# Sorted expert rows: register numbers four at a time, one transfer a block, routing a step earlier, four identity matmuls ahead of each group

### What is the reference?

```python
h = tok(x)                                   # window of 9, softmax weights
h = h + attn(layernorm(h), q_weight)         # sigmoid(q x^T) x, per sequence
xn = layernorm(h)
probs = softmax(xn @ gate_w + gate_b)
top_probs, top_idx = top_k(probs, 2); top_probs /= sum(top_probs)
hidden = silu(xn @ w1[e]) * (xn @ w2[e])     # e: the token's two experts
out = h + sum over the two of top_probs * (hidden @ w3[e])
```

### Which lines change?

It does five things. Registers are loaded by a call that takes four numbers and has no check of their bounds in the run; TensorE loads a group's four expert numbers once, behind the `hidden` of the group before, and uses them in `hidden` and `project`, where it loaded each number by itself in both. A block is read back by one transfer of 68 columns, not by one of 68 and one of 64; the high part is copied from the 64 partitions alone, and the low part is written to the other 64. Four matmuls of the identity by itself stand ahead of each group's weights; their output is overwritten. The routing of a sequence follows its logits in the same step, and its ranks and rows are placed earlier in the next one.

```diff
@@ -49,6 +49,7 @@
 PP, PJ = 112, TOK // 112
 PARTS = (0, 14, 27, 40, 53)
 EACH = 10
+WARM = 4
 BIG = 3.0e38
 assert NBLK % GRP == 0 and PP * PJ == TOK
 
@@ -179,7 +180,7 @@
 
 
     place[0] = a_base
-    xin = [at(f"xin{k}", [BLK, GRP, C + XR]) for k in range(LOADS)]
+    xin = [at(f"xin{k}", [BLK, GRP, XR]) for k in range(LOADS)]
     xg = [at(f"xg{k}", [128, GRP * BLK], F32R) for k in range(2)]
     sil = [at(f"sil{k}", [BLK, GRP, HID]) for k in range(2)]
     prod = [at(f"prod{k}", [BLK, GRP, HID]) for k in range(2)]
@@ -308,9 +309,12 @@
 
 
         sp.wait_ge(total_ready, 1)
-        for e in range(E):
-            end = sp.value_load(total_i[0:1, e:e + 1], min_val=e * CAP, max_val=e * CAP + TOK)
-            sp.dma_start(x_d[bass.ds(end, BLK), :], pad[:, e, :]).then_inc(pads_stored, 16)
+        for e in range(0, E, 4):
+            _, ends = nc.values_load_multi_w_load_instructions(
+                total_i[0:1, e:e + 4], engines=[mybir.EngineType.SP], min_val=0, max_val=E * CAP - BLK,
+                skip_runtime_bounds_check_because="an expert has at most TOK rows of its CAP")
+            for j in range(4):
+                sp.dma_start(x_d[bass.ds(ends[j], BLK), :], pad[:, e + j, :]).then_inc(pads_stored, 16)
         sp.wait_ge(h2_stored, NB * 32)
         sp.dma_start(h2[:], h2_d.rearrange("(p j) c -> p j c", j=PJ)).then_inc(h2_loaded, 16)
         sp.wait_ge(table_ready, 1)
@@ -321,12 +325,12 @@
             if g >= LOADS:
                 sp.wait_ge(xg_ps, g - LOADS + 1)
                 sp.wait_ge(share_ready, g - LOADS + 1)
+            _, starts_at = nc.values_load_multi_w_load_instructions(
+                first_i[0:1, g * GRP:(g + 1) * GRP], engines=[mybir.EngineType.SP], min_val=0,
+                max_val=E * CAP + (SPARE - 1) * BLK, skip_runtime_bounds_check_because="the table's blocks lie in x_d")
             for j in range(GRP):
-                i = g * GRP + j
-                at_row = sp.value_load(first_i[0:1, i:i + 1], min_val=0, max_val=E * CAP + (SPARE - 1) * BLK)
-                rows = x_d[bass.ds(at_row, BLK), :]
-                sp.dma_start(xin[g % LOADS][:, j, C:C + XR], rows).then_inc(xb_loaded[g % LOADS], 16)
-                sp.dma_start(xin[g % LOADS][:, j, 0:C], rows[:, 0:C]).then_inc(xb_loaded[g % LOADS], 16)
+                sp.dma_start(xin[g % LOADS][:, j, :], x_d[bass.ds(starts_at[j], BLK), :]
+                             ).then_inc(xb_loaded[g % LOADS], 16)
 
         for k in range(STORES):
             sp.wait_ge(y_stored[k], len(range(k, NG, STORES)) * GRP * 16)
@@ -603,7 +607,7 @@
             act.wait_ge(xg_ps, g + 1)
             if g >= 2:
                 act.wait_ge(h_ready, g - 1)
-            act.copy(xg[g % 2][:], ps[:, 0, :]).then_inc(xhi_sb, 1)
+            act.copy(xg[g % 2][0:C, :], ps[0:C, 0, :]).then_inc(xhi_sb, 1)
 
         def silus(g):
             act.wait_ge(h_ready, g + 1)
@@ -790,9 +794,9 @@
         def back(b):
             pe.wait_ge(o_sb, b + 1)
             if b >= 1:
-                pe.wait_ge(gate_sb, b - 1)
+                pe.wait_ge(h2_ready, b)
             if b >= 2:
-                pe.wait_ge(rank_sb, b - 2)
+                pe.wait_ge(rank_sb, b - 1)
             for t in range(NT):
                 last = nc.tensor.transpose(ps[0:TW, 7, t * C:(t + 1) * C], o_t[:, t * TW:(t + 1) * TW],
                                            ident[0:C, 0:C])
@@ -822,7 +826,6 @@
 
         def ranks(b):
 
-            pe.wait_ge(h2_ready, min(b + 3, NB))
             pe.wait_ge(gate_sb, b + 1)
             pe.wait_ge(chosen_ready, b + 1)
             nc.tensor.matmul(ps[0:TW, 7, 256:256 + NT * E], ltri[:], chosen[:].rearrange("q t e -> q (t e)"),
@@ -840,11 +843,13 @@
             if here:
                 values(b, par, 0)
                 scores(b, par, 2)
-            if tail:
-                back(b - 1)
+            if 0 <= b - 3 < NB:
+                ranks(b - 3)
             if here:
                 values(b, par, 1)
                 scores(b, par, 3)
+            if tail:
+                back(b - 1)
             if b == 0:
                 pe.wait_ge(h_sb, NPAIR)
             if b + 1 < NB:
@@ -852,18 +857,16 @@
             if here:
                 values(b, par, 2)
                 scores(b, par, 4)
+            if lag:
+                gates(b - 2)
+            if here:
                 values(b, par, 3)
                 scores(b, par, 5)
-            if 0 <= b - 3 < NB:
-                ranks(b - 3)
             if b + 1 < NB:
                 query(b + 1, 1 - par)
             if here:
                 values(b, par, 4)
                 scores(b, par, 6)
-            if lag:
-                gates(b - 2)
-            if here:
                 values(b, par, 5)
                 values(b, par, 6)
 
@@ -892,22 +895,27 @@
             last.then_inc(table_ps, 1)
 
         def x_in(g):
-            pe.wait_ge(xb_loaded[g % LOADS], (g // LOADS + 1) * GRP * 32)
+            pe.wait_ge(xb_loaded[g % LOADS], (g // LOADS + 1) * GRP * 16)
             if g:
                 pe.wait_ge(xlo_sb, g)
             for j in range(GRP):
-                last = nc.tensor.transpose(ps[:, 0, j * BLK:(j + 1) * BLK], xin[g % LOADS][:, j, 0:2 * C], ident[:])
+                last = nc.tensor.transpose(ps[0:C, 0, j * BLK:(j + 1) * BLK], xin[g % LOADS][:, j, 0:C], ident[:])
             last.then_inc(xg_ps, 1)
 
-        def expert_of(i):
-            return pe.value_load(expert_i[0:1, i:i + 1], min_val=0, max_val=E - 1)
+        def experts_of(g):
+            _, e = nc.values_load_multi_w_load_instructions(
+                expert_i[0:1, g * GRP:(g + 1) * GRP], engines=[mybir.EngineType.PE], min_val=0, max_val=E - 1,
+                skip_runtime_bounds_check_because="the table holds the numbers of experts")
+            return e
 
         def hidden(g):
             pe.wait_ge(xlo_sb, g + 1)
             if g >= 2:
                 pe.wait_ge(prod_done, g - 1)
+            for _ in range(WARM):
+                nc.tensor.matmul(ps[:, 2 + 2 * (g % 2), 0:128], ident[:], ident[:], start=True, stop=True)
             for j in range(GRP):
-                e = expert_of(g * GRP + j)
+                e = chosen_by[g][j]
                 into = ps[:, 2 + 2 * (g % 2) + j // 2, (j % 2) * 2 * HID:(j % 2 + 1) * 2 * HID]
                 x_j = xg[g % 2][:, j * BLK:(j + 1) * BLK]
                 for w in (w_hi, w_lo):
@@ -938,9 +946,12 @@
         pe.wait_ge(w_split, 1)
         x_in(0)
         pe.wait_ge(table_ready, 1)
+        chosen_by = {0: experts_of(0)}
         for g in range(NG + 2):
             if g < NG:
                 hidden(g)
+            if g + 1 < NG:
+                chosen_by[g + 1] = experts_of(g + 1)
             if g + 1 < NG:
                 x_in(g + 1)
             if 0 <= g - 1 < NG:
@@ -1202,30 +1213,34 @@
             nc.vector.sem_inc(slots_ready, 1)
 
         def step(b):
-            par, tail, late = b % 2, 0 <= b - 1 < NB, 0 <= b - 3 < NB
+            par, tail, lag, late = b % 2, 0 <= b - 1 < NB, 0 <= b - 2 < NB, 0 <= b - 3 < NB
             if tail:
                 attended(b - 1)
+            if b == 1:
+                var_a(2)
+                normed_a(2)
             if late:
-                for part in range(0, 6):
-                    route(b - 3, part)
+                choose(b - 3)
+                place_rows(b - 3)
             if tail:
                 residual(b - 1)
-            if late:
-                for part in range(6, 11):
-                    route(b - 3, part)
-                choose(b - 3)
             if b + 1 < NB:
                 key_lo(b + 1, 1 - par)
+            if b == 1:
+                var_a(NPAIR - 1)
             if tail:
                 variance(b - 1)
-            if late:
-                place_rows(b - 3)
+            if lag:
+                logits(b - 2)
+                for part in range(0, 3):
+                    route(b - 2, part)
             if b + 1 < NB:
                 query_lo(b + 1, 1 - par)
             if tail:
                 normed(b - 1)
-            if 0 <= b - 2 < NB:
-                logits(b - 2)
+            if lag:
+                for part in range(3, 11):
+                    route(b - 2, part)
 
         def w_low(k):
             dve.wait_ge(act_const, 2 + k)
...
@@ -1282,8 +1293,7 @@
 
         def x_low(g):
             dve.wait_ge(xhi_sb, g + 1)
-            low = xg[g % 2][C:128, :]
-            tt(low, ps[C:128, 0, :], low.bitcast(F32), ALU.subtract).then_inc(xlo_sb, 1)
+            tt(xg[g % 2][C:128, :], ps[0:C, 0, :], xg[g % 2][0:C, :].bitcast(F32), ALU.subtract).then_inc(xlo_sb, 1)
 
         def products(g):
             dve.wait_ge(sil_done, g + 1)
@@ -1296,8 +1306,8 @@
 
         def shares(g):
 
-            meta = xin[g % LOADS][:, :, 2 * C:C + XR].rearrange("q j r -> q r j")
-            dve.wait_ge(xb_loaded[g % LOADS], (g // LOADS + 1) * GRP * 32)
+            meta = xin[g % LOADS][:, :, C:XR].rearrange("q j r -> q r j")
```

(2 more changed lines are left out.)

### Where does the old version spend its time?

How to read it: one execution, slowest core, us unless ns; L and a number is a source line. 1 busy time by engine, 2 the same in 40 slices (tenths; PEclk the granted TensorE clock), 3 DMA queues, 4 the chain that set the end, 5 groups by cost and what they waited for, 6 DMA issues and landing times.

```text
span 578.5 us, 7536 instructions
## 1 busy us (share of the span) xinstructions
PE 381.4 (66%) x1870; PEld 277.8 (48%) x1870; DVE 252.6 (44%) x726; ACT 165.0 (29%) x259; POOL 270.8 (47%) x263
## 2 busy tenths in 40 slices
PE   6766869859999999451000006897899889987800
PEld 5433557435666555341000004776677677776600
DVE  1869936634577777757000002333333333333205
ACT  0496644415554554100000002222222222222100
POOL 2000507451147777786777710255555555555540
PEclk9897965959999999855555555557655665567555
DMA  2490020201121221111341012222222222221028
GB/s 62 100 143 1 0 55 1 67 14 40 33 44 38 52 60 35 30 20 31 62 113 21 22 30 42 51 59 58 55 57 57 58 57 56 56 58 44 19 81 253
DMA packets 76955, 30.87 MB, mean 53 GB/s; under 512 B 68388, under 2 KB 72484, under 8 KB 76804
## 3 DMA queue, kind: packets, MB, share of 16 engines
q1 hardware_dynamic: 68784, 23.49, 19.1%
q0 software_dynamic: 7552, 6.84, 4.7%
q10 hardware_dynamic: 580, 0.07, 0.1%
HBM read 16.26 MB, written 10.96 MB: 47 GB/s over the span
## 4 chain that ended last, share of the span: by engine, by line
PE 47%; POOL 18%; issue 12%; DVE 9%; DMA 5%; SPq 4%; ACT 4%; POOLq 0%; DVEq 0%
POOL x_d L416 15%; PE ps L915 14%; PE ps L932 7%; PE ps L775 5%; PE ps L786 4%; PE ps L899 4%; PE ps L923 4%; PE ps L727 2%; DMA y<-y_d 2%; ACT th L472 2%; POOL y_d L430 2%; SPq L258 2%; PE ps L819 1%; SPq L260 1%; DMA xk<-in_x 1%
## 5 line engine op out<-in xcount | busy, mean ns | idle before, releaser
L430 POOL DMA_INDIRECT y_d<-yb,goes_to x108 | 103.4, 957 | 119.6 <-DVE yb L1317 94.3
L416 POOL DMA_INDIRECT x_d<-xrow,slot_i x112 | 119.8, 1069 | 36.3 <-issue 36.3
L1286 DVE TENSOR_TENSOR xg<-ps,xg 64x512 fp32r<-64x512 f32 x27 | 18.8, 695 | 178.4 <-ACT xg L606 178.4
L606 ACT CAST xg<-ps 128x512 fp32r<-128x512 f32 x27 | 15.8, 586 | 220.2 <-PE ps L899 220.2
L915 PE MATMUL ps<-w_hi,xg 128*128 x108 | 57.7, 534 | 28.7 <-issue 20.1
L899 PE MATMUL ps<-ident,xin 128*128 128x128 f32 x108 | 28.5, 420 | 71.4 <-DMA xin<-x_d 71.4
L542 ACT ACTIVATE att<-ps 108x744 f32<-108x744 f32 (+1 forms) x56 | 43.3, 789 | 66.9 <-PE ps L775 66.9
L899 PEld LDWEIGHTS ps<-ident,xin 128*128 128x128 f32 x108 | 21.6, 217 | 71.6 <-issue 71.6
L915 PEld LDWEIGHTS ps<-w_hi,xg 128*128 128x128 f32 x108 | 28.7, 265 | 55.3 <-issue 55.3
L786 PE MATMUL ps<-att,xs 108*64 108x372 f32 (+1 forms) x224 | 49.3, 529 | 8.4 <-DVE o_t L1120 8.2
L932 PE MATMUL ps<-w_s,prod_t 128*128 x216 | 52.6, 392 | 3.0 <-issue 2.0
(11 more groups left out here) (183 smaller groups left out, 617.5 us busy)
## 6 DMA issues: line engine op xcount, KB each, us to landing
xin<-x_d SPq DMA_DIRECT2D x108, 34.0 KB, 1.7
xin<-x_d SPq DMA_DIRECT2D x108, 32.0 KB, 1.8
xs<-xn_all SPq DMA_DIRECT2D x16, 189.0 KB
y<-y_d SPq DMA_DIRECT2D x6, 364.0 KB, 8.5
w_f<-in_L_ffn_w SPq DMA_DIRECT2D x4, 512.0 KB
x_d<-xrow,slot_i POOLq DMA_INDIRECT x112, 2.3
y_d<-yb,goes_to POOLq DMA_INDIRECT x108, 2.2
h<-h_d SPq DMA_DIRECT2D x1, 1484.0 KB, 8.5
```

Of the source, the lines that this page charges most:

```text
L416: nc.gpsimd.indirect_dma_start(x_d, bass.IndirectOffsetOnAxis(ap=slot_i[0:rows, b, k, t:t + 1], axis=0), xrow[0:rows, b, t, :], None).then ...
L430: nc.gpsimd.indirect_dma_start(y_d, bass.IndirectOffsetOnAxis(ap=goes_to[g % STORES][:, j:j + 1], axis=0), yb[g % STORES][:, j, :], None). ...
L1286: tt(low, ps[C:128, 0, :], low.bitcast(F32), ALU.subtract).then_inc(xlo_sb, 1)
```

### How fast was the old version?

| | before |
|---|---|
| time, median of 3 | 580.26 us |
| profiled execution, its own time | 580.29 us |
| its span in the trace | 578.5 us |
| TensorE busy | 381.4 us (66%) |
| GpSimd busy | 270.8 us (47%) |
| VectorE busy | 252.6 us (44%) |
| ScalarE busy | 165.0 us (29%) |
| mean granted TensorE clock | 0.69 of full speed |

### What happened to the run time?

Run time went down by 11.5%.

The changed kernel takes 0.8853 of the time before (95% interval 0.8821 to 0.8884), which is 513.7 us beside 580.25 us: 66.5 us less. Two of its five executions, the profiled one among them, took 9 to 11 us longer than the others and are left out of the ratio, so of the profile only the stages from the scatter on are read here.

A forecast was written before the change was run, and what follows sets the result against it. The prediction took TensorE's instruction stream to bound the 27 expert groups, at 7.2 us each. From 580.3 us it took off 43 for the groups, 2.5 for their start and 1 for routing: 534 us, range 518 to 560.

The forecast's parts named there:

- TensorE's instruction stream, not its array, set the pace: Expert groups: 7.2 us a group at clock 0.50 or 0.74, so TensorE's instruction stream is the limit.
- The step that failed: Expert groups: 5.6 us a group, 1.6 us less, 27 times, 43 us, with TensorE needing about 5.5 us.
- the floor: Expert groups: below TensorE's 5.5 us GpSimd takes over, four scatters making 5.0 us a group.
- 1.8 and 0.5 us off the 7.2, with 0.7 and 1 us on: Per group: `hidden` from 3.8 to 2 us, `project` half a us less; batched load costs 0.7, identity matmuls 1 us.
- the identity matmuls would bring the clock which a group then needs: Expert groups: identity matmuls may bring a denser stream and higher clock, with which TensorE would need about 5.5 us.
- the halved packets: Block reads: the halved packets were said to cost nothing that a wait shows.
- 2.5 us for the start of the groups: Ahead of the groups: one transfer a block and a batched load bring the first group 2.5 us earlier.
- 1 us for the attention stage: Earlier routing: frees only 1 us, since 62 scatters stand behind GpSimd's last normalisation anyway.
- The other side: Expert groups: clock stays half, identity matmuls add 2 us; 8.2 us a group, about 604 us whole; chance of slower 0.10.

### Why the prediction named the right mechanism and too small a gain

The forecast was 534 us, 518 to 560; the ratio says 513.7 us, faster than the range. The main cause of the gain is that TensorE loaded a register number, and checked its bounds, eight times in each group, 0.47 us each in its own queue, and that SyncE issued two transfers and such a load for each block. One load for four numbers and one transfer a block let a group run at the pace of GpSimd's four scatters: 5.05 us where it was 7.0 us, 52 of the 66.5 us. Three limits lay one above the other:

| limit of a group | what it is | shown by |
|---|---|---|
| 7.0 to 7.2 us | TensorE's queue with eight single register loads | before; with TensorE's single loads put back into the changed kernel 573.78 us |
| 6.4 us | SyncE's eight transfers and four single loads | TensorE's load of four numbers alone in the kernel before: 563.0 us |
| 5.0 us | GpSimd's four scatters, 0.96 us and 0.30 us of issue each | the changed kernel: 68 scatters in 85 us |

- **Right: TensorE's instruction stream, not its array, set the pace.** The prediction read this from a group that took 7.2 us at either clock. With the four identity matmuls alone the granted clock of the groups rose from 0.59 to 0.94, and the time did not move (581.21 us beside 580.24).
- **The step that failed: 5.6 us a group, 43 us in all, because TensorE would still need about 5.5 us.** The prediction had the floor right, GpSimd's 5.0 us, and stayed 0.6 us above it for TensorE's sake. At full clock and without a wait TensorE turned a group of the changed kernel round in 3.9 us, so GpSimd's scatters set the pace. It had put a group's weight matmuls at 2 us and the identity matmuls at 1 us at full clock; they took 1.0 and 0.9 us. The load of four numbers, put at 0.7 us, took 0.33 us, and the next transpose started 0.11 us behind the last weight matmul. Nor did the 5.5 us follow from its terms: 1.8 and 0.5 us off the 7.2, with 0.7 and 1 us on, leave 6.6 us. From the first to the last scatter of results the trace has 557.35 - 370.07 = 187.3 us before and 501.81 - 366.72 = 135.1 us after: 52 us, not 43.
- **Wrong: that the identity matmuls would bring the clock which a group then needs.** They brought the clock (1.00, and 0.84 without them) and no time: the changed kernel without them took 512.1 us. With TensorE's load of four numbers alone, in a stretch at a clock of 0.50, the transposes of the rows, those of the products and the projection start 0.91, 0.86 and 1.56 us ahead of what follows them, and the eight weight matmuls take 1.84 us: 5.2 us, hardly longer than GpSimd's part. No run held the groups of the changed kernel at half clock.
- **Missed: SyncE's reads as the next limit.** The prediction said that the halved packets cost nothing that a wait shows, and priced the reads only ahead of the first group. But their issue was the next limit, at 6.4 us a group: with TensorE's load of four numbers alone, the stretch from the first to the last scatter of results took 170.1 us, 17 of the 52 us. With the reads changed and TensorE's single loads kept, the groups gained nothing, 188.3 us. So the second part pays only with the first.
- **Too small: 2.5 us for the start of the groups.** GpSimd's idle time between its last row scatter and its first result fell from 34.73 to 25.97 us, 8.8 us. With TensorE's single loads kept it was 30.55 us, 4.2 us less than before, about what the reads explain: the four blocks of the first group were issued in 4 x 1.57 = 6.3 us and now in 2.2 us. With the reads as they were and TensorE's load of four numbers it stayed at 34.44 us. So the other 4.6 us, too, came only with both.
- **Wrong: 1 us for the attention stage.** It is true that 62 row scatters stand behind GpSimd's last normalisation whatever the routing does. But the normalisation itself came earlier, by a part of the diff that the prediction did not price: the variances of the last pairs moved behind the copy for which TensorE waited 8.22 us. That move alone gave 580.09 - 573.29 = 6.8 us. The reordered routing shows no gain on top of it: GpSimd's last normalisation stood at 240.05 us with the move alone, at 239.98 us with the whole change without identity matmuls, and at 242.66 us with the whole change but TensorE's single loads.
- **The other side**, that the identity matmuls would add 2 us a group at half clock and the whole take 604 us (by its own terms, 1 us a group more, 607 us), did not come: in the kernel before they raised the clock and left the time as it was.

The terms, from the trace before and that of the change without identity matmuls: the last row scatter starts 333.86 - 327.40 = 6.5 us earlier, the stretch from there to the first scatter of results is 10.7 us shorter, the scatters of results take 52.1 us less, the end 0.4 us less; together 69.7 us, within rounding the 69.6 us between their spans (578.5 and 508.9 us). The prediction had 1, 2.5, 43 and nothing.

Left open: how much of SyncE's gain is the single transfer and how much the load of four numbers, and what the checks of bounds cost by themselves. None of these was tried alone. As an estimate from SyncE's timeline, the second transfer takes 0.48 us of each block, so that without it alone the reads of a group would take about 4.5 us, less than GpSimd's 5.05; and of a single load's 0.47 us on TensorE the check is 0.17.

### What carries over to other kernels?

When a stage takes the same time at two clocks, its limit is not the array: look for short idle times ahead of each instruction put down to "issue", and count the register loads in that queue. Before pricing a fix, write down the period of every queue in the ring, DMA issue and scatters included: the gain of removing the first limit ends at the next longest, and here removing the second alone brought nothing. Matmuls put in for the clock are worth testing by leaving them out; and each moved line of a diff deserves a look at who waited for it.

### What did the runs show of the hardware?

- A single register load, with a check of its bounds, holds up the queue that it stands in: on TensorE 0.30 us for the load and 0.17 us for the check, and the next weight load stood behind 0.58 to 0.66 us of idle time in a stretch at a granted clock of 0.89; on SyncE there were 0.75 us between two blocks. Four numbers in one call took 0.33 us, and in the changed kernel, where TensorE makes it a group ahead, no wait for "issue" was left on TensorE in 85 us. The Trainium skill, "DMA: Bandwidth & Descriptors", section "Latency and other measured facts", gives a floor of about 600 ns for a `tensor_load`. The trace does not agree: the loads of one number took 294 to 327 ns, those of four 329 to 363 ns, and the idle time of some 0.6 us on TensorE has the check in it too.
- A matmul of 256 columns in fp32r starts 0.21 us behind the one before at a clock of 0.50 (1.2 GHz) and 0.11 to 0.12 us at 1.00 (2.4 GHz), while its listed duration is 0.41 or 0.28 us. The Trainium skill, "TensorE: Matmul & The Clock Gate", section "Wait — 56ns, not 53.3ns?", states a start-to-start time of the columns divided by 1.2 GHz, and by 2.4 GHz plus some 2.5 ns; for 256 columns that is an estimate of 0.213 and 0.109 us, and the trace comes close to both.
- The granted clock rose to 1.00 with four identity matmuls in front of each group, and to 0.84 without them once the register loads were gone; before the change it was 0.59. In no pair of kernels that differ in the identity matmuls alone did the time follow the clock.
